# Where the row maximum products stand among TensorE's maxima, scores and weighted sums in a vision transformer kernel

### What does this kernel compute?

```python
feat = einsum('blc,hc->blh', unfold(x, 7, 7, 3, 3, 3, 3), W) + b          # the convolution
scores = jnp.einsum('bqhd,bkhd->bhqk', q, k) * scale
weights = jax.nn.softmax(scores, axis=-1)
attn = jnp.einsum('bhqk,bkhd->bqhd', weights, v).reshape(b, l, c)
...
idx = jnp.argmax(probs, axis=-1)                                          # one expert of 8 for each token
hid = jax.nn.gelu(jnp.einsum('nd,edf->enf', t, W1) + b1[:, None, :])
```

### What does the change do?

In each step the row maximum products of place 4 now stand directly behind the weighted sums, ahead of the maxima of that place; the order in which the ring's banks are handed out follows. All tables of places were searched once more with this order: `MAX_AHEAD`, `MAX_MORE`, `ROWS_AT`, `FIRST_AT`, `ROWS_AFTER`, and the tables for the chains and sums on all engines, most of whose entries stay or move by one to three places. The number and kind of instructions stay as they were.

```diff
@@ -170,23 +170,23 @@
-FIRST_AT = {'mean.0': 3,
+FIRST_AT = {'mean.0': 4,
  'mean.1': 4,
  'var.0': 7,
- 'var.1': 9,
+ 'var.1': 10,
  'q.0': 10,
  'qp.0': 10,
- 'k.0': 10,
+ 'k.0': 12,
  'kp.0': 12,
  'q.1': 13,
  'qp.1': 13,
  'k.1': 16,
- 'kp.1': 18,
- 'v.0': 21,
+ 'kp.1': 19,
+ 'v.0': 20,
...
-ROWS_AFTER = 14
+ROWS_AFTER = 15
...
-MAX_AHEAD = ((0, 1), (1, 1), (4, 1), (9, 1), (10, 1), (11, 2), (12, 1), (13, 1), (14, 2), (15, 1), (18, 1), (19, 1), (24, 2),
- (25, 1), (26, 2), (29, 1), (30, 2), (31, 1), (32, 1), (33, 1), (36, 2), (37, 2), (39, 2), (40, 1), (43, 1), (44, 1),
- (46, 1), (47, 1), (49, 2), (51, 1), (52, 1), (54, 1), (57, 1), (58, 1), (60, 1), (61, 1), (62, 2), (63, 1), (64, 2),
- (65, 1), (66, 1), (67, 1), (70, 1), (74, 2), (75, 2), (76, 1), (77, 2), (78, 1), (81, 2), (82, 1))
-MAX_MORE = ((3, 4, 7, 4, 3, 5, 7, 4, 5, 2, 3, 2), (4, 3, 3, 4, 5, 3, 3, 6, 9, 2, 3, 0), (5, 4, 1, 4, 7, 1, 5, 3, 5, 1, 1, 2),
- (1, 3, 4, 0, 4, 4, 4, 4, 4, 4, 3, 2), (3, 4, 6, 4, 8, 1, 3, 5, 2, 0, 3, 4), (1, 3, 0, 4, 2, 3, 4, 3, 5, 6, 3, 0),
- (6, 3, 2, 3, 5, 3, 2, 5, 4, 1, 2, 0), (0, 0, 0, 0, 0, 0, 0, 0, 0, 0, 0, 0))
+MAX_AHEAD = ((0, 1), (1, 2), (4, 1), (9, 1), (10, 1), (11, 2), (12, 1), (13, 1), (14, 1), (15, 1), (18, 1), (19, 1), (21, 1),
+ (24, 2), (25, 1), (26, 2), (29, 1), (30, 2), (31, 1), (32, 1), (33, 1), (36, 3), (37, 2), (39, 1), (40, 1), (43, 1),
+ (44, 1), (46, 1), (47, 1), (49, 2), (51, 1), (52, 1), (54, 1), (57, 1), (58, 1), (59, 1), (60, 1), (61, 1), (62, 2),
+ (63, 1), (64, 2), (65, 1), (66, 1), (67, 1), (70, 1), (74, 2), (75, 2), (76, 1), (77, 2), (78, 1), (81, 2), (82, 1))
+MAX_MORE = ((3, 3, 7, 3, 4, 5, 8, 3, 5, 2, 3, 2), (4, 3, 4, 4, 5, 3, 3, 5, 9, 1, 4, 1), (5, 5, 0, 4, 6, 1, 5, 3, 5, 1, 1, 2),
+ (0, 3, 4, 2, 3, 4, 4, 4, 3, 4, 5, 1), (3, 4, 6, 4, 8, 1, 3, 5, 2, 0, 3, 3), (1, 3, 1, 4, 2, 2, 4, 3, 5, 6, 3, 1),
+ (5, 3, 4, 2, 5, 1, 2, 6, 4, 1, 2, 0), (0, 0, 0, 0, 0, 0, 0, 0, 0, 0, 0, 0))
 ROWS_AT = ((None, None, None, (5, 0)), ((6, 0), (9, 0), (11, 0), (13, 4)), ((17, 4), (19, 4), (23, 0), (23, 4)),
- ((27, 4), (29, 4), (33, 4), (36, 0)), ((41, 0), (45, 4), (47, 4), (49, 0)), ((55, 0), (55, 0), (58, 4), (63, 4)),
- ((64, 0), (68, 0), (71, 0), (71, 4)), ((77, 0), (78, 4), (82, 4), (84, 4)))
+ ((27, 4), (29, 4), (33, 4), (35, 4)), ((41, 0), (45, 4), (47, 4), (49, 0)), ((55, 0), (55, 0), (58, 4), (64, 4)),
+ ((64, 0), (67, 4), (70, 4), (72, 0)), ((76, 0), (78, 4), (82, 4), (84, 4)))
...
-    (0, 1): {"out.0": (-4, 4), "out.1": (2, 4), "var.0": (0, 0), "q.0": (1, 0), "var.1": (4, 1), "v.0": (7, 1),
-             "k.0": (2, 2), "mean.1": (3, 2), "q.1": (5, 1), "k.1": (6, 0), "v.1": (8, 0), "mean.0": (-1, 3)},
-    (1, 1): {"v.1": (7, 0), "var.1": (3, 4), "out.0": (-5, 3), "mean.0": (-1, 0), "k.0": (2, 3), "var.0": (0, 1),
+    (0, 1): {"out.0": (-4, 4), "out.1": (2, 4), "var.0": (0, 0), "q.0": (1, 0), "var.1": (4, 2), "v.0": (7, 1),
+             "k.0": (2, 1), "mean.1": (3, 2), "q.1": (5, 1), "k.1": (6, 0), "v.1": (8, 0), "mean.0": (-1, 3)},
+    (1, 1): {"v.1": (7, 0), "var.1": (3, 4), "out.0": (-5, 3), "mean.0": (-1, 3), "k.0": (2, 3), "var.0": (0, 1),
              "k.1": (6, 1), "q.0": (1, 0), "out.1": (3, 0), "mean.1": (3, 1), "v.0": (6, 4), "q.1": (5, 0)},
-    (0, 2): {"out.0": (-2, 1), "mean.0": (-1, 0), "var.0": (0, 0), "var.1": (4, 0), "out.1": (2, 1),
...
@@ -414,7 +414,7 @@
     order = ahead + [use for of, j in heads_in(u, s, 0) for use in row_uses(of, [j])]
     for j in range(GH):
         order += [f"s{u}.{s}.{j}"] + more[j:j + 1]
-    return order + more[GH:] + [use for of, j in heads_in(u, s, 4) for use in row_uses(of, [j])]
+    return order + [use for of, j in heads_in(u, s, 4) for use in row_uses(of, [j])] + more[GH:]
 
 
 def slot_uses():
@@ -1047,10 +1047,10 @@
                         chain_steps(u, s, j)
                     if (u, s) != (0, 0):
                         weighted(*((u, s - 1) if s else (u - 1, STEPS - 1)))
+                    for of, j in heads_in(u, s, 4):
+                        max_rows(of, j)
                     for of, n in more[GH:]:
                         maxima(of, n)
-                    for of, j in heads_in(u, s, 4):
-                        max_rows(of, j)
                     chain_steps(u, s, 4)
             weighted(UNITS - 1, STEPS - 1)
 
```

More of the change, by code:

```diff
@@ L349 @@
 POOL_AT = {
-    (1, 0): {"normalise.0": (3, 0), "normalise.1": (5, 0), "rest.0": (5, 4), "rest.1": (6, 0), "low.0": (6, 4),
-             "low.1": (7, 4)},
[L352 to L357, removed]
+    (1, 0): {"normalise.0": (4, 0), "normalise.1": (6, 0), "rest.0": (6, 0), "rest.1": (6, 0), "low.0": (6, 0),
+             "low.1": (8, 4)},
+    (0, 1): {"normalise.0": (0, 4), "rest.0": (2, 0), "normalise.1": (2, 4), "low.0": (4, 4), "rest.1": (4, 4),
+             "low.1": (5, 0)},
+    (1, 1): {"normalise.0": (2, 0), "rest.0": (3, 0), "normalise.1": (3, 4), "low.0": (3, 0), "rest.1": (5, 4),
+             "low.1": (7, 4)},
+    (0, 2): {"normalise.0": (3, 4), "normalise.1": (4, 0)},
+    (1, 2): {"number.0": (-12, 0), "normalise.0": (-12, 0), "scatter.0": (-2, 0), "scatter.1": (-2, 0)},
 }
 PLACES = 5
-SUMS_AT = (((6, 3), (7, 3), (8, 2), (9, 4)), ((12, 3), (13, 3), (14, 0), (15, 4)), ((18, 4), (19, 3), (20, 3), (18, 4)),
[1 row of a table removed]
+SUMS_AT = (((6, 3), (7, 0), (8, 2), (10, 4)), ((12, 3), (13, 1), (14, 0), (15, 4)), ((18, 4), (19, 3), (20, 3), (18, 4)),
[1 row of a table added]
  ((43, 3), (43, 4), (43, 4), (45, 4)), ((48, 3), (49, 4), (50, 1), (50, 0)), ((54, 3), (54, 2), (55, 3), (58, 4)),
[2 rows of a table removed]
[2 rows of a table added]
  ((96, 3), (97, 1), (97, 1), (97, 4)))
```

### What did one profiled run look like?

The page is one execution under the profiler, slowest core; times in us unless marked ns, Lnnn a source line. Parts: engine busy times, 40 slices in busy tenths (PEclk is TensorE's granted clock), DMA queues, the critical chain, the costliest instruction groups (busy, mean ns, idle before and its releaser), DMA issues.

```text
span 477.7 us, 9552 instructions; the slowest of 8 cores (461.6 to 477.7 us)
## 1 busy us (share of the span) xinstructions
PE 429.8 (90%) x2898; PEld 288.5 (60%) x2898; DVE 327.0 (68%) x713; ACT 292.6 (61%) x698; POOL 132.8 (28%) x252
## 2 busy tenths in 40 slices
PE   6999999999899989999999999999999806878794
PEld 3999889985444545555455455555553403878793
DVE  1799986997888985786888858878961412444342
ACT  3345333216558867898878699777889721445462
POOL 2000322016334221343221532122121340244354
PEclk9999999999999998999999999999999965699998
DMA  8970702333003333003342013379100126061110
GB/s 209 307 251 3 238 1 45 68 71 68 0 1 64 67 61 132 0 2 71 72 98 83 2 27 71 71 135 215 33 1 1 29 86 148 21 141 29 27 33 26
DMA packets 22995, 35.92 MB, mean 75 GB/s; under 512 B 6107, under 2 KB 17276, under 8 KB 22882
## 3 DMA queue, kind: packets, MB, share of 16 engines
q1 hardware_dynamic: 21538, 32.23, 27.3%
q0 software_dynamic: 1408, 3.09, 2.3%
HBM read 23.36 MB, written 6.30 MB: 62 GB/s over the span
## 4 chain that ended last, share of the span: by engine, by line
PE 55%; SPq 13%; DVE 9%; ACT 7%; issue 6%; DMA 3%; another core or an unknown queue 2%; POOL 2%; ACTq 1%; DVEq 1%; POOLq 0%
PE ring L763 34%; SPq L687 12%; PE CV L763 10%; PE O L763 10%; DVE rm L1394 3%; ACT P L1146 3%; DMA big<-w_conv 2%; DMA stack_second<-parts 1%; PE CV L944 1%; DVE qk L1377 1%; DVE sq L1371 1%; ACT P L1178 1%; DVE x_parts L1298 1%; ACTq L1224 1%
## 5 line engine op out<-in xcount | busy, mean ns | idle before, releaser
L1394 DVE TENSOR_REDUCE rm<-ring 120x1 f32<-120x360 f32 x384 | 181.6, 525 | 32.0 <-PE ring L763 30.1
L1146 ACT ACTIVATE P<-ring 120x360 f32<-120x360 f32 x384 | 154.3, 474 | 36.5 <-PE ring L763 32.1
L763 PE MATMUL ring<-big 96*120 96x360 bf16 (+1 forms) x384 | 98.5, 328 | 1.8 <-ACT big L1138 0.5
L763 PE MATMUL ring<-stack_second 96*120 96x360 bf16 (+1 forms) x384 | 96.6, 330 | 3.7 <-DMA stack_second<-parts 2.1
L763 PEld LDWEIGHTS ring<-stack_second 96*120 96x120 bf16 (+1 forms) x384 | 47.2, 132 | 49.5 <-issue 26.0
L763 PEld LDWEIGHTS ring<-big 96*120 96x120 bf16 (+1 forms) x384 | 48.0, 132 | 36.6 <-issue 19.3
L1670 POOL CAST rmp<-rm 120x6 bf16<-120x6 f32 x96 | 20.1, 209 | 121.7 <-DVE rm L1403 96.7
L1178 ACT ACTIVATE P<-ring,b 128x120 f32<-128x120 f32 x104 | 28.9, 364 | 24.5 <-PE ring L763 17.7
L763 PE MATMUL O<-P,v_second 120*32 120x360 f32 x384 | 39.0, 478 | 4.0 <-issue 3.2
L763 PE MATMUL O<-P,v_first 120*32 120x360 f32 x384 | 39.0, 478 | 0.0
L763 PE MATMUL ring<-x_parts,wch 128*128 128x360 f32 x196 | 38.3, 344 | 0.0
(11 more groups left out here) (158 smaller groups left out, 583.5 us busy)
## 6 DMA issues: line engine op xcount, KB each, us to landing
raw<-x SPq DMA_DIRECT2D x12, 570.0 KB, 6.2
big<-parts SPq DMA_DIRECT2D x96, 45.0 KB, 2.1
stack_second<-parts SPq DMA_DIRECT2D x96, 45.0 KB, 2.1
w<-c_w SPq DMA_DIRECT2D x16, 256.0 KB, 5.8
big<-w_conv SPq DMA_DIRECT2D x6, 448.0 KB, 9.8
tile_rows<-sorted_rows SPq DMA_DIRECT2D x5, 483.8 KB, 8.3
sorted_rows<-c_empty SPq DMA_DIRECT2D x1, 1935.0 KB, 19.6
sorted_rows<-c_empty SPq DMA_DIRECT2D x1, 1209.4 KB, 22.3
```

What stands on the lines that cost most here:

```text
L763: return nc.tensor.matmul(out_ap, lhsT, rhs, start=start, stop=stop, skip_group_check=True, **kw)
L1146: nc.scalar.activation(P[n % NP][:, j % 2, :], half(use)[0:KB, :], ACT.Exp, scale=SCALE).then_inc(read[slot(use)], 1)
L1394: nc.vector.tensor_reduce(rm[u % 2][:, n // 2, n % 2:n % 2 + 1], half(use)[0:KB, :], AX.X, ALU.max).then_inc(read[slot(use)], 1)
```

### How long did it take before?

| what | value |
|---|---|
| time, median of three executions | 476.0 us (475.14 to 487.2) |
| the profiled execution's own time | 479.48 us |
| its span, slowest core (core 5) | 477.7 us |
| spans of the other cores | 461.6 to 472.3 us |
| TensorE busy | 429.8 us (90%) |
| VectorE busy | 327.0 us (68%) |
| ScalarE busy | 292.6 us (61%) |
| GpSimd busy | 132.8 us (28%) |
| TensorE on the chain that ended last | 55% of the span |

### What was expected?

The prediction took TensorE, nearly full in attention, as the limit. It took half of two waits, 1.8 us, from 476.0 us and counted the table search as nothing, giving about 474 us, between 470 and 479.

### What happened to the run time?

Run time went up by 0.63%.

The changed kernel takes 478.69 us (median of 16 executions, lowest 475.02) against 475.44 us for the kernel before in the same comparison: a ratio of 1.0063 with a 95% interval of 1.0036 to 1.0091. It is slower by about 3 us, by less than 2%, but clear of noise. Ratios here compare undisturbed executions alone, so they are not quotients of the medians.

What follows compares the result with a forecast made beforehand.

Steps and rivals of the forecast that it cites:

- the search over the other tables: All tables of places other than the new product order: small moves about an engine 98% busy, counted as nothing.
- The busy share of TensorE from 150 to 350 us: In attention, TensorE busy for 195.4 of 200 us, so only 4.6 us of idle time could be given back.
- The sum: Whole kernel: 476.0 us less 1.8 us of waiting, about 474 us.
- The term of 1.8 us: In attention, half of TensorE's waits for the stacked operand and the values, taken off the path that sets the end.
- the wait for the stacked operand: TensorE's wait in attention before a pair of heads' first scores, 2.1 us, one of the two largest that tables can move.
- the wait for the values: TensorE's wait for the values in attention, 1.6 us, the other of the two largest that tables can move.
- The lead of a row maximum product: Products go out earlier by 0.33 us per maximum passed; first scores about a microsecond earlier, mostly while TensorE has other work.
- The way to the other side: GpSimd's split, about 1 us, unfinished at row maximum products: half a microsecond stall at 17 places, adding 8.5 us, 484 us.

### Why was the prediction wrong?

The prediction said 474 us, a gain of 1.8 us; the measured outcome is a loss of about 3 us (478.69 against 475.44 us, ratio 1.0063). The time lies inside the stated 470 to 479 us, but the sign was wrong. The main cause: one entry of a GpSimd table put a 1.55 us subtraction ahead of GpSimd's row-maximum operations. It then runs while VectorE comes to the closing maximum of a head and stretches that from 0.17 to 1.34 us; TensorE waits 1.55 us for a ring bank, and at the wait its granted clock falls to half, 1.2 GHz, for 3.4 us or more on seven cores of eight. With that entry put back in the changed kernel the time was 473.81 us, a ratio of 0.9978 to the kernel before (0.9944 to 1.0011); with that entry alone in the kernel before it was 478.6 us, a ratio of 1.011 (1.0013 to 1.0207).

- The step that failed: the search over the other tables was counted as nothing, as small moves about an engine that is 98% busy. The engine moved was GpSimd, busy for 28% of the span, and the move set when it collides with VectorE. The busy share of TensorE from 150 to 350 us says nothing of the stretch ahead of it: there, from 126 to 132 us, TensorE was already idle for 2.25 of 6 us on one core of the kernel before.
- The sum was in microseconds of waiting, at a clock taken as granted. The wait itself proved nearly free: on cores whose clock held, the first two of attention's eight units, counted from the end of the convolution, took 82.5 to 82.7 us with the entry alone, and 82.1 to 83.2 us before. The half-clock stretches cost 1.3 to 1.7 us for each 3.4 us, and five of the eight cores of the changed kernel had 6.8 us of them in the first unit, the two slowest among them. Those two took 86.1 us for the two units, 2.9 to 4.0 us more than before.
- The term of 1.8 us, half of two waits: the wait for the stacked operand did fall, from 2.1 to 0.7 us on the slowest cores and from 2.5 to 1.7 us as a mean of all eight. But part of that is only that TensorE arrives later, as the kernel with the entry alone shows, whose second unit is shorter (33.3 to 33.5 us, against 34.0 to 35.1 us before on cores at full clock) while the two units together are not. Of the wait for the values, 1.6 us, 0.5 us went and the part of 1.0 us near 130 us stayed, at 1.1 us.
- The lead of a row maximum product by the maxima ahead of it, 0.33 us each, was said to fall mostly on time that TensorE fills anyway. Nothing measured speaks against that, but there was hardly a lead to lose: the new order alone measured 1.001 (0.9979 to 1.0041), and it moved one group past two maxima. In the changed kernel, too, only one of the 17 groups at the end of a step has maxima behind it, and only one maximum, since a step's maxima first fill the places behind its four score products and `MAX_MORE` exceeds 4 at no other of these steps. What changed is mostly the tables.
- The way to the other side was put in the right neighbourhood but in the wrong place: GpSimd's five-operation split was to be unfinished when TensorE came to the row maximum products, at 17 places. No such wait is among TensorE's waits from 130 to 390 us on any core. At 16 of these places the new order passes no maxima, and the split takes 1.7 us from its first start to its last end (141.29 to 143.02 us on core 5 of the kernel before), not about 1. What GpSimd held up was VectorE. It did so in the kernel before as well, where closing maxima of 1.18 and 0.82 us cost TensorE waits of at most 0.39 us; the new meeting stands where TensorE had no work in between.

The rest of the difference is small. With the entry put back, the changed tables take 81.6 to 82.1 us for the first two units, against 82.1 to 83.2 us before on cores at full clock; later units grow and shrink against each other, as the seventh at 33.5 against 32.2 us and the third at 34.1 against 34.5 us.

What stays open: on four cores of the changed kernel, both of the slowest among them, the clock fell a first time at 128 to 133 us, ahead of the subtraction and of the long wait. So the subtraction did not bring the first 3.4 of their 6.8 us. There TensorE waits 1.1 us for VectorE in the changed kernel and 1.0 us in the kernel before; in both, an addition of VectorE just ahead (128x360, 0.53 us elsewhere) takes 1.2 to 1.3 us beside a GpSimd operation. Neither the kernel before nor the one with the entry put back shows that fall in its profile, though the latter has the changed kernel's order on every engine up to there and the same wait. The cause of that first fall was not settled, and it was not tested by a run of its own; one execution of each kernel was profiled, so how often it comes is not known.

### What carries over to other kernels?

When tables for several engines change together, look first at the idle engine whose order changed, and ask which instruction of a busier engine its long operations will now meet: here a 1.55 us operation on an engine that is 28% busy decided the time. Then ask what the third engine has to do meanwhile: the same meeting cost TensorE 1.2 us in one place and at most 0.39 us at a time in another. A short stall of TensorE can be free as waiting and still cost, if the clock falls behind it; price the two apart by comparing cores of one run whose clock held with cores whose clock fell. When a search over many entries loses, comparing the instruction order of each engine finds the few real moves: GpSimd's order in the first unit differed by one instruction, and putting that one back decided the case.

### What did the runs show of the hardware?

A VectorE maximum of 120x6 elements, 0.17 us alone, took 1.34 us when a GpSimd subtraction of 128x720 elements had begun 0.23 us before it; both ended within 0.02 us of each other. TensorE's clock fell at an idle stretch of 1.40 to 1.55 us, on three of eight cores with the entry alone and on seven of eight in the changed kernel, while a wait of 0.38 us in the same place left it at full speed on all eight. In the changed kernel it also fell at a wait of 1.1 us, on four cores of eight, and in the kernel with the entry put back at none after the same wait. The same instruction order under the same wait of 1.40 us kept the clock on core 1 and lost it on core 0 of one run, and the first unit took 49.2 us on one and 52.0 us on the other.
